# The copies of the transposed softmax from PSUM into T, made by ScalarE in place of VectorE

**Trace summary.** One profiled execution on the slowest core, in us unless ns is written; L12 is line 12 of the kernel. 1 busy time (PEld: TensorE's weight loads), 2 busy tenths in 40 slices (PEclk: granted clock), 3 DMA queues, 4 the chain that ended last, 5 costly groups with the idle time before them and its releaser, 6 DMA issues.

```text
span 1151.5 us, 18956 instructions
## 1 busy us (share of the span) xinstructions
PE 950.2 (83%) x7200; PEld 370.1 (32%) x7200; DVE 919.7 (80%) x1803; ACT 812.5 (71%) x1152; POOL 352.9 (31%) x323
## 2 busy tenths in 40 slices
PE   5689979898888988879798887879888887988870
PEld 4433323333333323323233332323323332332320
DVE  2589878979898887979789797978979897897960
ACT  0148778777777868767686877768677776868780
POOL 3000240514324141512414151341414224141527
PEclk9989999999999999999999999999999999999995
DMA  9480296895959698695959869596995959599438
GB/s 346 173 324 6 66 348 245 277 352 199 378 211 351 224 332 309 212 349 182 367 207 339 320 212 357 193 335 219 329 321 182 370 208 353 210 329 324 186 147 328
DMA packets 57594, 308.63 MB, mean 268 GB/s; under 512 B 6816, under 2 KB 8096, under 8 KB 57248
## 3 DMA queue, kind: packets, MB, share of 16 engines
q1 hardware_dynamic: 57504, 307.42, 73.4%
HBM read 156.40 MB, written 150.99 MB: 267 GB/s over the span
## 4 chain that ended last, share of the span: by engine, by line
DVE 31%; PE 26%; DMA 22%; ACT 10%; issue 6%; POOL 4%; SPq 0%; POOLq 0%; DVEq 0%
DMA out<-ring 13%; DVE ring L864 10%; PE acc_ps L475 9%; DMA ring<-in_x 8%; PE lg_ps L431 6%; DVE Tlow L842 5%; POOL ring L344 4%; DVE T L828 3%; ACT acc_ps L629 3%; ACT junk L607 3%; PE tr_ps L452 3%; PE acc_ps L483 3%; DVE E L794 3%; ACT L592 2%; PE acc_ps L490 2%
## 5 line engine op out<-in xcount | busy, mean ns | idle before, releaser
L629 ACT ACTIVATE acc_ps<-acc_ps,gb,gs 128x1024 f32<-128x1024 f32 (+1 forms) x288 | 335.2, 1164 | 250.4 <-PE acc_ps L483 248.8
L475 PE MATMUL acc_ps<-T,Wt 128*128 128x512 f16 (+1 forms) x1728 | 471.4, 402 | 27.1 <-DVE ring L864 26.4
L344 POOL TENSOR_SCALAR ring<-ring,aff 128x1536 f32<-128x1536 f32 x176 | 288.2, 1648 | 247.8 <-DVE Tlow L842 211.6
L864 DVE SCALAR_TENSOR_TENSOR ring<-acc_ps,ring 128x1024 f32<-128x1024 f32 (+1 forms) x288 | 344.4, 1196 | 14.2 <-PE acc_ps L490 12.8
L607 ACT ACTIVATE junk<-ring 128x1024 bf16<-128x1024 f32 (+1 forms) x288 | 298.5, 1037 | 3.2 <-DVE ring L864 1.3
L475 PEld LDWEIGHTS acc_ps<-T,Wt 128*128 128x128 f16 x1728 | 142.7, 98 | 309.6 <-issue 127.7
L431 PE MATMUL lg_ps<-ring,A 128*32 128x384 f32 x1536 | 157.4, 530 | 73.9 <-DMA ring<-in_x 60.3
L842 DVE COPY Tlow<-T 16x1598 f16<-16x1598 f16 (+5 forms) x288 | 193.1, 671 | 4.3
L483 PE MATMUL acc_ps<-Tlow,Wt 64*128 64x512 f16 x576 | 187.1, 404 | 0.0
L490 PE MATMUL acc_ps<-T,Wt 64*128 64x512 f16 x576 | 182.2, 396 | 3.6 <-ACT acc_ps L629 3.6
L329 POOL TENSOR_TENSOR aff<-gst 128x2 f32<-128x2 f32 x16 | 3.1, 193 | 528.7 <-DVE gst L878 528.7
(11 more groups left out here) (108 smaller groups left out, 552.1 us busy)
## 6 DMA issues: line engine op xcount, KB each, us to landing
ring<-in_x SPq DMA_DIRECT2D x192, 768.0 KB, 7.0
out<-ring SPq DMA_DIRECT2D x176, 768.0 KB, 8.3
out<-staged SPq DMA_DIRECT2D x16, 768.0 KB, 8.7
ring<-in_pos SPq DMA_DIRECT2D x1, 4096.0 KB, 14.4
ring<-in_kwT SPq DMA_DIRECT2D x1, 256.0 KB, 2.8
ring<-in_vwT SPq DMA_DIRECT2D x1, 256.0 KB, 3.0
ring<-in_qw SPq DMA_DIRECT2D x1, 256.0 KB, 3.9
ring<-in_owT SPq DMA_DIRECT2D x1, 256.0 KB, 4.4
```

Of the source, the lines that this page charges most:

```text
L344: nc.gpsimd.tensor_scalar(normalised(j, u), place(j, u), aff[:, 2, h:h + 1], aff[:, 4, h:h + 1], ALU.mult, ALU.add).then_inc(norm_done, 1)
L475: nc.tensor.matmul(acc, Wt[:, h * PASSES + dx, :], T[:, k % 2, 1 + y0:1 + y0 + rows, 1 + x0 + dx:1 + x0 + dx + cols], start=dx == 0 and no ...
L629: return nc.scalar.activation(flat, flat, ACT.Gelu, bias=gb[:, h:h + 1], scale=gs[:, h:h + 1])
L864: nc.vector.scalar_tensor_tensor(out=v, in0=acc.rearrange("p a (y x) -> p (a y) x", x=COLS)[:, 0:TILE_ROWS[k % BLOCKS], :], scalar=1.0, in ...
```

**Timings so far.**

| What | Value |
|---|---|
| time, median of 3 | 1155.29 us (1153.15 to 1156.97) |
| profiled execution | 1153.55 us, span 1151.5 us |
| TensorE busy | 950.2 us (83%) |
| VectorE busy | 919.7 us (80%) |
| ScalarE busy | 812.5 us (71%) |
| GpSimd busy | 352.9 us (31%) |
| copies of tr16 into T | 192, 107.9 us on VectorE |
| HBM traffic | 267 GB/s over the span |

**Reference program.**

```python
# x: (16, 256, 96, 96) f32; 16 prototypes; all weights given
xp = x + resize(pos_embed)
q = einsum('bchw,dc->bhwd', xp, q_w) + q_b
k = prototypes @ k_w.T + k_b
v = prototypes @ v_w.T + v_b
attn = softmax(q @ k.T * c ** -0.5)              # 16 probabilities a pixel
out = conv1x1(attn @ v, out_w) + out_b
dw = depthwise_conv3x3(out)
y = out + gelu(batchnorm(dw)) + x
result = groupnorm(y, 8 groups) * gn_g + gn_b    # statistics over the whole image
```

**Modification.** ScalarE makes each copy from tr16 into T, with an activation of the function Copy, in place of VectorE's tensor copy. In the loop over tiles, the copies of groups 0 and 2 stand behind the Gelu of the tile behind which TensorE turns that group, ahead of the squares; those of groups 1 and 3 stand ahead of the Gelu of the tile in which TensorE turns the group. The semaphores and the size of the copies are the same.

```diff
+COPY_FIRST, COPY_SECOND, COPY_THIRD, COPY_FOURTH = T2_FIRST, T2_SECOND, T2_THIRD, T2_FOURTH
...
+            def copy_probs(t, k, g, used):
+                if g == 0:
+                    until(act, out_done, used)
+                act.wait_ge(t2_done, T2G * t + g + 1)
+                kb = k % BLOCKS
+                first, rows = sum(GROUPS[kb][:g]), GROUPS[kb][g]
+                nc.scalar.activation(T[:, k % 2, first:first + rows, 2:2 + W],
+                                     tr16[:, 0:rows * W].rearrange("p (y x) -> p y x", x=W), ACT.Copy).then_inc(t2_copied, 1)
...
                     for n in range(COUNT[kb]):
                         if n == 0 and fronted(t + 1):
                             exponent(t + 1)
                             nc.scalar.activation(warm[:, :], neghalf[:, :], ACT.Gelu)
+                        if n == COPY_SECOND[kb]:
+                            copy_ahead(1)
+                        if n == COPY_FOURTH[kb]:
+                            copy_ahead(3)
                         act.wait_ge(conv_done, PASS * i + BEFORE[k] + n + 1)
                         gelu(k, n).then_inc(gelu_done, 1)
+                        if n == COPY_FIRST[kb]:
+                            copy_ahead(0)
+                        if n == COPY_THIRD[kb]:
+                            copy_ahead(2)
                         squares(i, k, SQUARES[kb][n])
...
-            def copy_probs(t, k, g, used):      # VectorE
...
-                nc.vector.tensor_copy(T[:, k % 2, first:first + rows, 2:2 + W],
-                                      tr16[:, 0:rows * W].rearrange("p (y x) -> p y x", x=W)).then_inc(t2_copied, 1)
...
-                    copy_ahead(0)
                     finish_tile(1)
-                    copy_ahead(1)
...
                     finish_tile(2)
...
-                    copy_ahead(2)
                     shift_ahead(0)
-                    copy_ahead(3)
                     front(add_l0, m, mb, 1)
```

More of the change, by code:

```diff
@@ L632, in _ @@
             take_pos(2)
+            for g in range(T2G):
+                copy_probs(0, 0, g, 0)
             def body(i):
@@ L636, in body, with copy_ahead @@
                     t, kb = RING * i + k, k % BLOCKS
+                    def copy_ahead(g):
+                        if fronted(t + 1):
+                            copy_probs(t + 1, (k + 1) % RING, g, PASS * i + BEFORE[k])
                     for n in range(COUNT[kb]):
@@ L819, in high_again @@
                 nc.vector.tensor_copy(z[:, :, 2, :], z[:, :, 0, :]).then_inc(probs_ready, 1)
-            def copy_probs(t, k, g, used):
[L823 to L827, removed]
-                nc.vector.tensor_copy(T[:, k % 2, first:first + rows, 2:2 + W],
-                                      tr16[:, 0:rows * W].rearrange("p (y x) -> p y x", x=W)).then_inc(t2_copied, 1)
             def shift_probs(t, k, part):
@@ L900, in _ @@
             dve.wait_ge(vec_setup, VEC_L2)
-            for g in range(T2G):
-                copy_probs(0, 0, g, 0)
             for part in range(2):
@@ L921, in ahead @@
                             what(*args)
-                    def copy_ahead(g):
-                        if fronted(t + 1):
-                            copy_probs(t + 1, (k + 1) % RING, g, PASS * i + BEFORE[k])
                     def shift_ahead(part):
```

**Forecast.** Three engines were taken to pace each other, TensorE busiest in the third block. First-block gain of 1.0 to 1.3 us against third-block lateness of 1.5 to 2.5 us: about +0.8 us an image, +12 us over 15 images, 1167 us, range 1138 to 1190.

**After the run.** Run time went up by 1.5%.

The changed kernel took 1171.39 us (median of 4 runs, 1167.12 to 1172.93), the kernel before in the same comparison 1154.22 us. The ratio is 1.0153 (95% interval 1.0098 to 1.0209): 1.5% slower. The spans of the two profiled executions are 1151.5 and 1169.6 us.

What follows compares the result with a forecast made beforehand.

Steps and rivals of the forecast that it cites:

- Which side, and how much: Whole kernel: about +0.8 us an image, 1167 us; slower by over 0.3% 0.55, within 0.3% 0.15, faster by over 0.3% 0.30.
- The gain in the first block: First block's chain: at most 2.0 us an image go, part stays behind GpSimd's passes; 1.0 to 1.3 us counted.
- The prediction's chain: One image's waits: sum of squares, VectorE with four T copies, GpSimd, store and reload to the logits, TensorE, ScalarE.
- The loss in the third block: Third block, on the chain: Gelu 5, Gelu 6 and the exponential come 1.5 to 2.5 us late.
- Its mechanism: Third block: copy behind Gelu 2 delays square 0, then edge tile's Gelu; for that behind Gelu 4 TensorE holds fourth group.
- The queue of the fourth copy behind three squares: Third block on ScalarE: the next copy queues behind three squares, and behind it Gelu 5, Gelu 6 and the exponential.
- The amount: Third block: ScalarE's busy time goes from 20.2 to 23.6 of 24 us.
- The copy's duration: One copy on ScalarE takes about 0.85 us, estimated from the exponential and the square; 0.56 us on VectorE.

**Why the prediction was right in its time, and where its steps were wrong.**

The main cause of the measured outcome: in the third block of each image, where TensorE is the pacemaker (busy 22.40 of 23.70 us before the change), two of the four copies stand behind a Gelu of about 1.17 us on ScalarE. The block is counted from its first Gelu to the next sum over an image; it took 23.77 us before and 24.92 us after, 1.15 us more in the median, and this is the whole loss: 15 times 1.15 us are 17.3 us, and the times differ by 17.2 us. TensorE has filled its one transpose buffer while that Gelu runs, and may not fill it again before the Gelu and then the copy (0.80 us) are done. That holds it 0.69 us longer at the first group and 0.31 us at the third. With only these two copies on ScalarE the block took 24.75 us and the kernel 1171.31 us (1.0110 of before); with only the two that stand ahead of a Gelu there, 23.77 us and 1157.69 us (0.9992). So 0.98 of the 1.15 us an image come from these two copies. They begin 0.7 us after their group is complete, because of the Gelu; this is read from the timeline, as neither was run there without it. The other 0.17 us come when all four copies are there and ScalarE has no gap left. That they are due to the amount of its work is borne out in part by a run with all four copies in which one square was taken out of that stretch: 24.77 us in the median, but still 24.97 in the mean, as in the changed kernel.

Point by point:

- **Which side, and how much.** Forecast was slower, 1167 us; measured 1171.39 us. The sum was a loss of about 2.0 us and a gain of about 1.2 us an image; measured were 1.15 and nothing. Both terms were too large, and the errors mostly cancelled: that the figure came so near was in good part luck.
- **The gain in the first block, 1.0 to 1.3 us.** This step failed. The second block does start 0.63 us earlier behind the sum (16.98 instead of 17.61 us), but the third block starts as before (43.18 against 43.20 us). In between TensorE's logits wait for reloaded input, 5.9 us an image instead of 4.3. GpSimd's first pass that waits for the shifted copies came 1.3 us earlier behind the sum (13.33 instead of 14.66 us) and so did the store behind it (issued at 14.98 instead of 16.30 us), but the store landed at 22.95 instead of 22.71 us and the reload behind it at 30.80 instead of 30.55. With the copies of the first two blocks alone moved, the kernel took 1150.46 us (0.9983, interval 0.9954 to 1.0012) and had the same long waits for input. The prediction's chain ran over a store and a reload to the logits, and it passed the gain on through them without a price. The transfers gave nothing of it back; that this is because the DMA engines were already busy, 0.97 of the time from 14 to 44 us behind the sum, is argued from the trace and not shown by a run.
- **The loss in the third block.** Its place was right, its size (1.5 to 2.5 us) too large: the last Gelu, Gelu 6 when they are numbered from 0, came 1.17 us later, counted from the block's first.
- **Its mechanism was half right.** That the copy behind Gelu 4 makes TensorE hold the fourth group was right, but is the small part, 0.31 us. The large part, 0.69 us, is the hold of the second group by the copy behind Gelu 2, in which the prediction saw only a delay of square 0 and of the edge tile's Gelu. (The square behind that copy is the one of the last tile of the block before; square 0 stands behind the edge tile's Gelu.) The queue of the fourth copy behind three squares, which it named too, costs nothing by itself: with that copy and the second on ScalarE in those very places the block took 23.77 us. With all four there it may be the rest: Gelu 5 comes 1.55 us later than before, against 0.98 us with the two copies behind a Gelu alone, and Gelu 6 comes 1.13 instead of 0.98 us later (medians).
- **The amount.** ScalarE "from 20.2 to 23.6 of 24 us" was the first thing named under the loss. It did rise, from 22.15 of 23.70 to 24.54 of 24.90 us. But taking a square (1.24 us) out in front of the block's third Gelu left the block at 24.95 us, and taking one out behind it brought 0.15 us in the median. The added work mostly fills gaps; the pace is still set by the hand-over to TensorE.
- **The copy's duration.** The estimate of 0.85 us held: 0.80 to 0.89 us, median 0.82, against 0.55 us on VectorE. The Trainium skill, page "ScalarE: Activation LUTs", section "What ACT_TABLE_LOAD costs", gives for an activation with immediate scale and bias 186 ns and 0.833 ns an element, by which 768 elements take 826 ns, an estimate. The 144 copies of that size took 801 to 837 ns, median 817, so the trace agrees.

VectorE became free of 100 us and nothing came of it. The Trainium skill, page "Perfetto Trace Analysis", section "Optimizing Scalar/DVE Operations", says that moving work to ScalarE may make sense where VectorE is saturated. Here VectorE was busy 80%; with these copies gone in two blocks out of three the time was the same (0.9983, interval 0.9954 to 1.0012).

**What to carry to other kernels.**

When a copy that frees a single buffer moves to another engine, don't weigh the two engines' busy times; look at what the new engine is doing when the buffer is filled. A long instruction just ahead of the copy in program order is paid by the engine that waits for the buffer, if it wants the buffer again soon, even where the copying engine has idle time a little later. And before a gain on a chain is counted, ask what the next transfer waits for; here the stores and reloads on the chain let none of it through.

An engine without gaps on the chain of waits is not yet the bound: take some of its work out of exactly that stretch. If gaps appear and the stretch stays, something else keeps the pace.

**What the runs showed that had not been expected.**

Two kernels gave ScalarE two copies each in the third block. With the two ahead of a Gelu it had 0.14 us of gaps in the 19.06 us from the third Gelu to the sum, as long a stretch as before the change; with the two behind a Gelu it had 0.84 us of gaps and the stretch was 1.0 us longer. How full the engine is and how long the stretch takes went opposite ways at equal work.

Moving one square into idle time at the second block's end did not help either kernel: the kernel before took 1155.23 us (1.0010), and the changed one 1178.06 us (1.0200 of before, interval 1.0157 to 1.0243) with the third block as long as ever. Whether that is slower than the changed kernel itself (1.0098 to 1.0209) is open. Moving the third block's early squares forward as well made the kernel before slower by 0.5% (1156.67 us, 1.0010 to 1.0084) with the third block at 23.77 us; that too is unexplained.
